# Four routing groups, routing in half steps, pads stored early, tanh on the gate product, eight row buffers

## The chip, the cores and the metric

The kernel runs on one core of a Trainium2 chip. The metric is the device time of one execution in microseconds (us), median of three runs. The core's engines each work through their own list of instructions in order and meet only at semaphores: PE (TensorE, matmuls and transposes; PEld is its weight load), DVE (VectorE), ACT (ScalarE), POOL (GpSimd, which here also issues the indirect DMAs) and SP (SyncE, which issues the plain DMAs; SPq in the profile).

## The reference, cut to what matters

Inputs are 32 batches of 128 tokens with 128 features. All is fp32.

```python
x = x + tanh(g_xattn) * xattn(layernorm(x), ctx)     # q, k, v of width 128, as 8 x 8 x 2
#   scores over the 8 positions n', separately for each of 8 positions n and 8 heads:
#   out = softmax(q k / sqrt(2)) v ; then Wo
x = x + tanh(g_ffn) * moe(layernorm(x))

def moe(x):                                    # 4096 tokens, 8 experts
    normed = layernorm(x) * gamma + beta
    probs = softmax(normed @ router_w.T)       # [4096, 8]
    top_v, top_i = top_k(probs, 2)
    gates = softmax(top_v)
    # each token: its two experts, weighted by the gates, and one shared expert
    y_e = (silu(h @ gate_e.T) * (h @ up_e.T)) @ down_e.T      # d_ff 384 (shared: 128)
```

## The kernel before, in words

The program is one long loop over slots i. In the attention stage slot i works on batch i (128 tokens, one per partition) with neighbours of it at other depths of a pipeline: x is normalised and transposed, PE makes q, k and v, DVE multiplies q by k (L950, L954), takes the maxima (L943), ACT the exponential (L767), DVE the weighted values (L938) and their sums (L939), POOL halves the weighted values by one addition (L444), PE adds up the rest (L648), DVE divides (L933, "attn"), and PE multiplies by Wo (L622). The row is then normalised again (DVE statistics, four small POOL operations L407 to L413, ACT L739) and stored beside a token number in `rows`.

Routing is done for a group of batches at once (`GROUPS`). A group of n batches ending with batch e is served at the end of DVE's work in four slots: `best` in slot e+5, `second_best` in e+6, `count_group` in e+7, `give_rows` in e+8: 5 to 7 small operations each, every one waiting for the one before. They find the two experts of each token, the token's place among all that go to that expert (PE adds up the counts, `place_pairs`), and its gates. From slot e+9 on POOL scatters the rows of the group to DRAM (`sorted_dram`, sorted by expert) by indirect DMAs, two for each batch ("halves"), as many per slot as `scatters_in(i)` says: 1, 2, 3, 2 in turn for i = 0, 1, 2, 3 mod 4 while i < 32, then 3 in slots 32 and 33, then 1.

From slot 32 (`TILE_0`) the expert stage runs: 71 tiles of 128 rows sorted by expert, tile n in slot 32+n. A table in three parts (`TABLE_GROUPS`; tiles 0 to 24, 25 to 40, 41 to 70) says from which row a tile starts and which expert it belongs to; the first part is made once batches 0 to 15 are routed, the second after batch 23, the third after batch 31. DVE makes it in four steps in the slots after `give_rows` (`count_tiles`, `add_tiles_up`, `make_table`, `keep_table`). SP reads the start of a tile from the table, waits until the row buffer (`xg`, `RING` of them) is free, which is when the scatter of the tile that used it has landed, and fetches 128 rows (L339). Before a tile of a new part it waits for that part of the table and for the scatters of its rows (`rows_out`). Before the third part it also runs `store_pads`: eight DMAs of filler rows behind each expert's last row, at places read from `pad_to`, and a wait for all of them (L320 to L326).

In slot 32+n PE has, in this order: gate and up product of tile n (L505, L506), the transpose of tile n+1's rows (L488), the transposes of `hid` of tile n-1 (L518), the down product of tile n-2 (L528). ACT has gamma and beta on tile n+1 (L772, `nTe`), tanh of the gate product of tile n (L775, which waits for the gate and the up product), the copy of tile n-1's transposed hid (L779). DVE has (tanh+1)*up (L996), the scaling of tile n-2's output by its gate (L1003, `y`), then gate*(that) (L1006, `hid`), and behind these what is due of routing and tables. POOL scatters y to DRAM (L400). Batches 24 to 31 are routed in slots 36 to 39, inside this stage; a PE instruction for it (`place_pairs`, L463; the transpose of the table, L569) stands between the gate and up products and L488. PE is kept off shared PSUM banks by waits in `bank_of_sums_free`.

At the end SP waits for all scatters, loads the two rows of every token back, POOL adds them, and DVE adds them to the shared expert's output, which PE has computed meanwhile. At the start PE runs eight bf16 matmuls (L575, `WARM`) before its first real work.

## Time and profile before

| what | us |
|---|---|
| median of three runs (lowest, highest) | 433.8 (432.25, 437.42) |
| the profiled execution, its own time | 433.98 |
| its span, first to last instruction | 432.2 |
| PE busy | 395.6 (92%) |
| DVE busy | 293.9 (68%) |
| ACT busy | 204.8 (47%) |
| POOL busy | 224.0 (52%) |
| mean granted clock of PE, as a share of the full one | 0.964 |

The shares are averages over three stages with different limits, so they say little by themselves. A row of a timeline gives the start, the duration, the engine, the line of the kernel, the operation and, in brackets, how long the engine had been idle before it and who ended that. A row of a group (page, `--lines`) gives the busy time in total, the mean duration of one in ns, and behind the bar the idle time before. [...]

### The profile page before, as it was taken

Reading aid. Unit: us, or ns where it says so; the run is one execution under the profiler, and the core shown is the slowest. Engines: PE = TensorE matmul, PEld = TensorE weight load, DVE = VectorE, ACT = ScalarE, POOL = GpSimd, SP = SyncE. Lnnn points to the kernel's source line nnn. Section 1 sums busy time; section 2 is a strip of 40 time slices with the busy share of each in tenths; the row PEclk is TensorE's granted clock in tenths of the full one; section 3 lists DMA queues with packets and bytes.
Section 4 is the critical chain, followed back from the end, with each engine's and each line's share of the span. In section 5 each row is a group of like instructions: output and inputs, shape, how many; then the busy total and the mean of one; then the engine's idle time right before and its main releaser. Section 6 shows DMA issues by size and latency. Waiting matters only on the chain.

```text
span 432.2 us, 7924 instructions
## 1 busy us (share of the span) xinstructions
PE 395.6 (92%) x2041; PEld 270.1 (62%) x2041; DVE 293.9 (68%) x762; ACT 204.8 (47%) x600; POOL 224.0 (52%) x299
## 2 busy tenths in 40 slices
PE   5999999999998999978878999999969999999994
PEld 2456766675665666655645767776656776766783
DVE  4399999999989999983558444555424444545496
ACT  2345665665665655434433444544424444444321
POOL 4145453478387877656356677743414333333381
PEclk8599999999999999997999999999969999999998
DMA  6970000001010000002112222221311112111393
GB/s 220 403 294 2 0 2 0 3 20 36 0 35 23 29 14 30 25 26 70 35 51 75 66 78 84 84 64 50 91 45 46 49 51 60 52 49 39 116 356 131
DMA packets 22120, 31.39 MB, mean 73 GB/s; under 512 B 4304, under 2 KB 15824, under 8 KB 21568
## 3 DMA queue, kind: packets, MB, share of 16 engines
q1 hardware_dynamic: 17184, 21.24, 15.0%
q0 software_dynamic: 4320, 9.38, 6.4%
q8 instruction: 21, 0.34, 0.3%
q10 hardware_dynamic: 576, 0.27, 0.3%
q14 instruction: 19, 0.16, 0.1%
HBM read 18.30 MB, written 12.57 MB: 71 GB/s over the span
## 4 chain that ended last, share of the span: by engine, by line
PE 46%; DVE 13%; issue 4%; DMA 3%; ACT 2%; SPq 1%; POOL 1%; DVEq 0%
PE bank L528 12%; PE bank L505 9%; PE bank L506 9%; PE bank L518 5%; DVE weighted L938 3%; PE bank L488 2%; PE bank L683 2%; PE bank L676 2%; PE bank L677 2%; DMA y_dram<-y,xg 1%; DVE prod L950 1%; DVE den L939 1%; PE bank L648 1%; DVE bank L954 1%; SPq L325 1%
## 5 line engine op out<-in xcount | busy, mean ns | idle before, releaser
L400 POOL DMA_INDIRECT y_dram<-y,xg x71 | 68.1, 959 | 99.3 <-DVE y L1003 99.0
L996 DVE SCALAR_TENSOR_TENSOR tanh<-tanh,bank 128x384 f32<-128x384 f32 x71 | 39.3, 554 | 97.8 <-ACT tanh L775 97.8
L772 ACT ACTIVATE nTe<-bank,columns_in 128x128 f32<-128x128 f32 x71 | 32.5, 458 | 108.3 <-PE bank L488 108.3
L385 POOL DMA_INDIRECT sorted_dram<-rows,row_to x64 | 63.3, 990 | 19.0 <-issue 16.7
L528 PE MATMUL bank<-w_dn,hidT 128*128 x426 | 65.5, 290 | 1.6 <-DVE y L1003 0.8
L528 PEld LDWEIGHTS bank<-w_dn,hidT 128*128 128x128 f32 x426 | 53.7, 193 | 10.9 <-issue 9.6
L444 POOL TENSOR_TENSOR weighted<-weighted 128x512 f32<-128x512 f32 x32 | 40.5, 1266 | 37.6 <-DVE weighted L938 37.3
L505 PE MATMUL bank<-w_gu,nTe 128*128 x142 | 59.2, 499 | 0.0
L506 PE MATMUL bank<-w_gu,nTe 128*128 x142 | 58.4, 493 | 0.0
L648 PEld LDWEIGHTS bank<-weighted,ident 128*128 128x128 f32 x256 | 34.0, 196 | 17.2 <-issue 12.9
L938 DVE TENSOR_TENSOR weighted<-bank,kv 128x1024 f32<-128x1024 f32 x32 | 38.9, 1214 | 3.1 <-ACT bank L767 3.1
L506 PEld LDWEIGHTS bank<-w_gu,nTe 128*128 128x128 f32 x142 | 27.6, 194 | 19.5 <-issue 1.2
L1006 DVE TENSOR_TENSOR hid<-bank,tanh 128x384 f32<-128x384 f32 x71 | 38.8, 547 | 0.1
L518 PE MATMUL bank<-ident,hid 128*128 128x128 f32 x213 | 36.0, 279 | 0.9 <-DVE hid L1006 0.9
L648 PE MATMUL bank<-weighted,ident 128*128 128x128 f32 x256 | 35.0, 281 | 1.2 <-POOL weighted L444 1.2
L779 ACT ACTIVATE hidT<-bank 128x384 f32<-128x384 f32 x71 | 34.9, 491 | 1.9 <-PE bank L518 1.9
L640 PE MATMUL bank<-smax,minus_ident 128*128 128x512 f32 x64 | 33.8, 610 | 1.0 <-DVE smax L943 1.0
L775 ACT ACTIVATE tanh<-bank 128x384 f32<-128x384 f32 x71 | 34.2, 481 | 1.1 <-PE bank L506 1.1
L653 PE MATMUL bank<-prod,ident 128*128 128x512 f32 x64 | 34.5, 623 | 0.0
L518 PEld LDWEIGHTS bank<-ident,hid 128*128 128x128 f32 x213 | 25.0, 143 | 12.3 <-DVE hid L1006 10.8
L704 ACT ACTIVATE attnT<-bank 128x128 f32<-128x128 f32 x32 | 8.9, 278 | 48.2 <-PE bank L590 48.2
L1003 DVE TENSOR_SCALAR y<-bank,xg 128x128 f32<-128x128 f32 x71 | 24.5, 345 | 3.9 <-PE bank L528 3.9
(170 smaller groups left out, 710.5 us busy)
## 6 DMA issues: line engine op xcount, KB each, us to landing
xg<-sorted_dram SPq DMA_DIRECT2D x71, 65.0 KB, 1.9
w_gu<-in_w_gu SPq DMA_DIRECT2D x1, 3072.0 KB, 17.6
c_all<-y_dram SPq DMA_DIRECT2D x8, 256.0 KB, 5.2
rows<-y_dram SPq DMA_DIRECT2D x8, 256.0 KB, 5.9
out<-x_all SPq DMA_DIRECT2D x8, 256.0 KB, 2.5
w_dn<-in_w_dn SPq DMA_DIRECT2D x1, 1536.0 KB, 20.8
x_all<-in_x SPq DMA_DIRECT2D x1, 1280.0 KB, 8.7
c_all<-in_ctx SPq DMA_DIRECT2D x1, 1280.0 KB, 11.2
```

What stands on the lines that cost most here:

```text
L385: pool.indirect_dma_start(sorted_dram, IndirectOffsetOnAxis(row_to[:, b, k:k + 1], 0), rows[:, b, k, :], None).then_inc(rows_out[part_of(b ...
L400: pool.indirect_dma_start(y_dram, IndirectOffsetOnAxis(xg[slot][:, ID:ID + 1].bitcast(INT32), 0), y[slot][:, :], None)\
L444: pool.tensor_tensor(weighted[s][:, 0:4, :], weighted[s][:, 0:4, :], weighted[s][:, 4:8, :], ALU.add).then_inc(folded, 1)
L505: pe.matmul(gate_ps[:, 0:F], nTe[k][:, :], w_gu_flat[:, bass.ds(experts[n] * (2 * F), F)], start=True, stop=True)
L506: pe.matmul(up_ps[:, 0:F], nTe[k][:, :], w_gu_flat[:, bass.ds(experts[n] * (2 * F) + F, F)], start=True, stop=True).then_inc(gu_ready, 1)
L518: last = pe.transpose(hidT_ps[k][:, c * 128:(c + 1) * 128], hid[k][:, c * 128:(c + 1) * 128], ident[:, :])
L528: last = pe.matmul(down_ps[:, 0:D], hidT[k][:, c * 128:(c + 1) * 128], w_dn_flat[:, bass.ds(experts[n] * (FC * D) + c * D, D)], start=(c = ...
L648: last = pe.matmul(sum_ps[:, 0:D], ident[:, :], weighted[b % 2][:, k, :], start=(k == 0), stop=(k == 3))
L779: act.activation(hidT[m % 2][:, :], hidT_ps[m % 2][:, 0:F], ACT.Copy, scale=0.5).then_inc(hidT_done, 1)
L938: dve.tensor_tensor(*weighted_of(b), ALU.mult).then_inc(weighted_done, 1)
L996: dve.scalar_tensor_tensor(tanh[n % 2][:, :], tanh[n % 2][:, :], 1.0, gu_ps[n % 2][1][:, 0:F], ALU.add, ALU.mult).then_inc(gated, 1)
L1006: dve.tensor_tensor(hid[n % 2][:, :], gu_ps[n % 2][0][:, 0:F], tanh[n % 2][:, :], ALU.mult).then_inc(hid_done, 1)
```

## The change

- `GROUPS` is four groups of 8 batches in place of five of 4, 6, 6, 8 and 8. The tables are made after the same batches (16, 24, 32), with the same tiles in each part.
- The steps of routing and of the tables are cut in two halves each. For the first three groups and the first table both halves run in one slot, as before. For the last group and the second and third table they run in slots of their own, and later: `STEPS_LATE`, `TABLE_STEPS_LATE`.
- `store_pads` is called at tile 26 (`PADS_AT`); the wait for its DMAs stays ahead of tile 41.
- `RING` is 8 in place of 6.
- The gate and the up product each have a semaphore. tanh waits for the gate product alone and stands ahead of `nTe` on ACT; on DVE `hid` stands ahead of `y`.
- `WARM` is 12 in place of 8, and `stay_busy` puts two bf16 matmuls of 512 columns behind the transpose of slots -3 to 0 and two before the score matmul of slots -2 and -1.

```diff
-GROUPS = ((0, 4), (4, 6), (10, 6), (16, 8), (24, 8))
-TABLE_GROUPS = (2, 3, 4)
+GROUPS = ((0, 8), (8, 8), (16, 8), (24, 8))
+TABLE_GROUPS = (1, 2, 3)
...
-        RING = 6
+        RING = 8
...
-        WARM = 8
+        WARM = 12
+        PADS_AT = 26
...
+        STEPS = {"best": (5, 5), "second": (6, 6), "place": 7, "exp": 7, "count": (7, 7), "counts": 8, "gates": 8, "give": (8, 8)}
+        STEPS_LATE = {"best": (5, 6), "second": (7, 8), "place": 10, "exp": 9, "count": (10, 11), "counts": 13, "gates": 13, "give": (14, 15)}
+        TABLE_STEPS = {"tiles": (9, 9), "add": (10, 10), "table": (11, 11), "turn": 12, "keep": 12}
+        TABLE_STEPS_LATE = {"tiles": (16, 17), "add": (18, 19), "table": (20, 21), "turn": 23, "keep": 24}
+        STEPS_OF = (STEPS | TABLE_STEPS, STEPS | TABLE_STEPS, STEPS | TABLE_STEPS_LATE, STEPS_LATE | TABLE_STEPS_LATE)
...
-                sp.wait_ge(spare_out, 16 * (1 + EXPERTS))
             for n in range(TILES):
                 k, j = table_of(n)
+                if n == PADS_AT:
+                    store_pads()
                 if j == 0:
                     if k == len(TABLE_GROUPS) - 1:
-                        store_pads()
+                        sp.wait_ge(spare_out, 16 * (1 + EXPERTS))
...
-                    if halves_out < TOP_K * B and slot_of(group_of(halves_out // TOP_K), 8) < i:
+                    if halves_out < TOP_K * B and slot_of(group_of(halves_out // TOP_K), "give", 1) < i:
...
-                pe.matmul(gate_ps[:, 0:F], ..., start=True, stop=True)
-                pe.matmul(up_ps[:, 0:F], ..., start=True, stop=True).then_inc(gu_ready, 1)
+                pe.matmul(gate_ps[:, 0:F], ..., start=True, stop=True).then_inc(gate_ready, 1)
+                pe.matmul(up_ps[:, 0:F], ..., start=True, stop=True).then_inc(up_ready, 1)
...
+            def stay_busy(n):
+                for _ in range(n):
+                    pe.matmul(attnT_ps[:, :].rearrange("p (a c) -> p a c", a=4), ones_bf[:, :], ones_bf[:, :].unsqueeze(1).broadcast_to([L, 4, 128]),
+                              start=True, stop=True)
...
                     pe.transpose(xnT_ps[:, 0:128], xn[b % 2][:, :], ident[:, :]).then_inc(xnT_ready, 1)
+                    if i <= 0:
+                        stay_busy(2)
...
                 b = i + 2
                 if inside(b):
+                    if i < 0:
+                        stay_busy(2)
...
+                if 0 <= n < TILES:
+                    act.wait_ge(gate_ready, n + 1)
+                    act.activation(tanh[n % 2][:, :], gu_ps[n % 2][0][:, 0:F], ACT.Tanh, scale=0.5).then_inc(tanh_done, 1)
                 m = n + 1
                 if 0 <= m < TILES:
                     act.wait_ge(xgT_ready, m + 1)
                     act.activation(nTe[m % 2][:, :], ...).then_inc(nTe_done, 1)
-                if 0 <= n < TILES:
-                    act.wait_ge(gu_ready, n + 1)
-                    act.activation(tanh[n % 2][:, :], gu_ps[n % 2][0][:, 0:F], ACT.Tanh, scale=0.5).then_inc(tanh_done, 1)
...
                     dve.wait_ge(tanh_done, n + 1)
+                    dve.wait_ge(up_ready, n + 1)
                     dve.scalar_tensor_tensor(tanh[n % 2][:, :], ...).then_inc(gated, 1)
+                if 0 <= n < TILES:
+                    dve.wait_ge(gated, n + 1)
+                    dve.tensor_tensor(hid[n % 2][:, :], ...).then_inc(hid_done, 1)
                 m = n - 2
...
                     dve.tensor_scalar(y[slot][:, :], ...).then_inc(y_done, 1)
-                if 0 <= n < TILES:
-                    dve.wait_ge(gated, n + 1)
-                    dve.tensor_tensor(hid[n % 2][:, :], ...).then_inc(hid_done, 1)
...
+                for half in (0, 1):
+                    for k in tables_at(i, "table", half):
+                        make_table(k, half)
+                    for k in tables_at(i, "add", half):
+                        add_tiles_up(half)
+                    for k in tables_at(i, "tiles", half):
+                        count_tiles(k, half)
+                    for g in groups_at(i, "give", half):
+                        give_rows(g, half)
+                    for g in groups_at(i, "count", half):
+                        count_group(g, half)
+                    for g in groups_at(i, "second", half):
+                        second_best(g, half)
+                    for g in groups_at(i, "best", half):
+                        best(g, half)
```

POOL, slots 30 to 32, the last attention slots. Before: the addition for batch 30, one scatter, the four operations of the second norm, the addition for batch 31, and the three scatters of slot 32.

```order
L444 TENSOR_TENSOR weighted<-weighted 128x512
L385 DMA sorted_dram<-rows,row_to 34688x144
L407 TENSOR_SCALAR vareps<-mv 128x2
L409 TENSOR_TENSOR rstd<-vareps,minus_half 128x2
L411 TENSOR_TENSOR mr<-mv,rstd 128x2
L413 TENSOR_SCALAR shift<-mr 128x2
L444 TENSOR_TENSOR weighted<-weighted 128x512
L385 DMA sorted_dram<-rows,row_to 34688x144 x3
```

The same place in the change (the lines are 18 further down, L462 is the addition, L403 the scatter):

```order
L462 TENSOR_TENSOR weighted<-weighted 128x512
L403 DMA sorted_dram<-rows,row_to 34688x144 x3
L425 TENSOR_SCALAR vareps<-mv 128x2
L427 TENSOR_TENSOR rstd<-vareps,minus_half 128x2
L429 TENSOR_TENSOR mr<-mv,rstd 128x2
L431 TENSOR_SCALAR shift<-mr 128x2
L462 TENSOR_TENSOR weighted<-weighted 128x512
L403 DMA sorted_dram<-rows,row_to 34688x144 x5
```

Two more scatters stand ahead of the norm and the last addition, and two of the five behind that addition (the other three belong to slot 32) are now of the second group: 32 halves, the rows of the first table, are out only with them.

DVE, the slot of `second_best` of the last group in the expert stage. Before, the whole step stands between one tile's `hid` (L1006) and the next tile's L996; PE's L463 waits for its last row, L832.

```order
L996 SCALAR_TENSOR_TENSOR tanh<-tanh,bank 128x384
L1003 TENSOR_SCALAR y<-bank,xg 128x128
L1006 TENSOR_TENSOR hid<-bank,tanh 128x384
L825 SCALAR_TENSOR_TENSOR others<-onehot,gap 128x64
L826 TENSOR_REDUCE top<-others 128x8
L828 TENSOR_TENSOR hit<-others,top 128x64
L829 TENSOR_TENSOR hit<-hit,expert_no 128x64
L830 TENSOR_REDUCE low<-hit 128x8
L831 TENSOR_TENSOR onehot<-expert_no,low 128x8x8
L832 TENSOR_TENSOR both<-onehot 128x64
```

In the change the first half of the step, one slot further on; the other four rows of it come a slot later, and PE's place matmuls two slots after those.

```order
L1038 SCALAR_TENSOR_TENSOR tanh<-tanh,bank 128x384
L1041 TENSOR_TENSOR hid<-bank,tanh 128x384
L1048 TENSOR_SCALAR y<-bank,xg 128x128
L854 SCALAR_TENSOR_TENSOR others<-onehot,gap 128x64
L855 TENSOR_REDUCE top<-others 128x8
L857 TENSOR_TENSOR hit<-others,top 128x64
```

`hid` now stands ahead of `y`, and three small rows in place of seven stand ahead of the next tile.

## Rows read from the trace of the kernel before

**Rows 1.** Windows by stage: stretch, busy PE, PEld, DVE, ACT, POOL, clock, DMA.

```profile
22.26:190.26 168.00, 158.06 (x833) 105.18 (x832) 157.11 (x388) 97.72 (x331) 102.77 (x146) 1.00 0.09 33
...
201.91:242.60 40.69, 34.29 (x186) 23.17 (x185) 25.18 (x100) 16.81 (x43) 21.11 (x23) 1.00 0.18 54
242.60:312.12 69.52, 69.52 (x380) 49.28 (x379) 34.53 (x82) 32.94 (x81) 41.24 (x43) 1.00 0.26 75
312.12:328.87 16.75, 12.66 (x57) 9.11 (x56) 5.21 (x14) 4.88 (x12) 3.83 (x4) 0.80 0.18 49
328.87:399.20 70.33, 69.53 (x376) 48.70 (x375) 34.69 (x82) 32.70 (x80) 25.89 (x27) 1.00 0.18 50
```

**Rows 2.** Timeline of DVE: L938 of batches 7, 8, 12, 14 and 18.

```profile
56.42 1.22 DVE L938 TENSOR_TENSOR weighted<-bank,kv 128x1024 f32<-128x1024 f32 x1
...
61.49 1.21 DVE L938 TENSOR_TENSOR weighted<-bank,kv 128x1024 f32<-128x1024 f32 x1
...
84.17 1.21 DVE L938 TENSOR_TENSOR weighted<-bank,kv 128x1024 f32<-128x1024 f32 x1
...
94.20 1.21 DVE L938 TENSOR_TENSOR weighted<-bank,kv 128x1024 f32<-128x1024 f32 x1
...
117.25 1.21 DVE L938 TENSOR_TENSOR weighted<-bank,kv 128x1024 f32<-128x1024 f32 x1
```

**Rows 3.** Timelines of POOL, SP and PE around the first tile.

```profile
188.25 0.99 POOL L385 DMA_INDIRECT sorted_dram<-rows,row_to  x1 [0.16 <-issue]
...
191.56 1.27 POOL L444 TENSOR_TENSOR weighted<-weighted 128x512 f32<-128x512 f32 x1 [0.66 <-DVE weighted L938]
...
191.61 6.54 SPq L339 DMA_DIRECT2D xg<-sorted_dram  x6
...
194.73 0.42 PE L488 MATMUL bank<-ident,xg 128*128 128x128 f32 x1
```

**Rows 4.** The page's row of the row scatters, and its DMA row of the fetches.

```profile
L385 POOL DMA_INDIRECT sorted_dram<-rows,row_to x64 | 63.3, 990 | 19.0 <-issue 16.7
...
xg<-sorted_dram SPq DMA_DIRECT2D x71, 65.0 KB, 1.9
```

**Rows 5.** Timeline of PE: the place matmul of the last group.

```profile
221.17 0.19 PE L463 MATMUL bank<-both,before_bf 128*128 128x64 bf16 x1 [1.41 <-DVE both L832]
```

**Rows 6.** Timeline of one tile, from its up product to its transposes.

```profile
286.50 0.81 PE L506 MATMUL bank<-w_gu,nTe 128*128 x2
...
287.45 0.46 ACT L772 ACTIVATE nTe<-bank,columns_in 128x128 f32<-128x128 f32 x1 [1.27 <-PE bank L488]
...
287.81 0.48 ACT L775 ACTIVATE tanh<-bank 128x384 f32<-128x384 f32 x1
...
288.32 0.56 DVE L996 SCALAR_TENSOR_TENSOR tanh<-tanh,bank 128x384 f32<-128x384 f32 x1 [1.21 <-ACT tanh L775]
...
288.79 0.35 DVE L1003 TENSOR_SCALAR y<-bank,xg 128x128 f32<-128x128 f32 x1
...
289.06 0.55 DVE L1006 TENSOR_TENSOR hid<-bank,tanh 128x384 f32<-128x384 f32 x1
...
289.86 0.49 PE L518 MATMUL bank<-ident,hid 128*128 128x128 f32 x3
```

**Rows 7.** Timeline of PE: L488 of tiles 9 and 10.

```profile
228.53 0.27 PE L488 MATMUL bank<-ident,xg 128*128 128x128 f32 x1
...
230.94 0.27 PE L488 MATMUL bank<-ident,xg 128*128 128x128 f32 x1
```

**Rows 8.** Timelines of SP and PE, and waits of SP, around tile 41.

```profile
308.25 4.89 SPq L325 DMA_DIRECT2D sorted_dram<-pads  x8
...
316.94 0.47 PE L488 MATMUL bank<-ident,xg 128*128 128x128 f32 x1 [4.09 <-DMA xg<-sorted_dram]
...
SPq L335 <- DMA sorted_dram<-pads: 1.2, 1, 1.2
```

**Rows 9.** Windows of the start, columns as in Rows 1.

```profile
12.00:15.40 3.40, 3.19 (x7) 1.93 (x8) 1.38 (x3) 1.49 (x6) 0.00 (x0) 0.50 0.94 376
...
18.90:22.20 3.30, 3.30 (x5) 0.90 (x3) 1.19 (x2) 0.75 (x2) 0.47 (x3) 0.50 0.98 424
```

More of the change, by code:

```diff
@@ L214, in attention_then_moe @@
         exp_summed = sem("exp_summed")
+        first_done = sem("first_done")
+        seconds_hit = sem("seconds_hit")
+        gates_given = sem("gates_given")
+        rounded = sem("rounded")
         places_picked = sem("places_picked")
@@ L536, in bank_of_sums_free @@
                     pe.wait_ge(y_done, i - TILE_0 - 2)
-                used = sum(slot_of(g, 5) < i for g in range(len(GROUPS)))
+                used = sum(slot_of(g, "best", 0) < i for g in range(len(GROUPS)))
                 if used:
                     pe.wait_ge(logits_used, used)
-                used = sum(slot_of(g, 8) < i for g in range(len(GROUPS)))
+                used = sum(slot_of(g, "give", 0) < i for g in range(len(GROUPS)))
                 if used:
                     pe.wait_ge(place_used, used)
-                used = sum(slot_of(g, 9) < i for g in TABLE_GROUPS)
+                used = sum(slot_of(g, "tiles", 0) < i for g in TABLE_GROUPS)
                 if used:
                     pe.wait_ge(counts_used, used)
-                used = sum(slot_of(g, 12) < i for g in TABLE_GROUPS)
+                used = sum(slot_of(g, "keep") < i for g in TABLE_GROUPS)
                 if used:
@@ L717, in _ @@
                     act.activation(x_all[:, col(b)], oproj_ps[:, 0:D], ACT.Copy).then_inc(x1_done, 1)
-                g = group_ending(i - 7)
-                if g is not None:
+                for g in groups_at(i, "exp"):
                     c = GROUPS[g][1]
@@ L723, in _ @@
                     act.activation(top2_exp[:, 0:c], top2[:, 0:c], ACT.Exp).then_inc(gap_exp_done, 1)
-                g = group_ending(i - 8)
-                if g is not None:
+                for g in groups_at(i, "gates"):
                     c = GROUPS[g][1]
@@ L881, in add_tiles_up @@
-            def add_tiles_up(k):
-                for j in range(3):
+                if half == 0:
+                    dve.wait_ge(first_done, g + 1)
+                    step(dve.scalar_tensor_tensor(others[:, 0:n, :], first, -1e30, gap[:, 0:n, :], ALU.mult, ALU.add))
+                    dve.tensor_reduce(top2[:, 0:n], others[:, 0:n, :], AX.X, ALU.max).then_inc(gaps_done, 1)
+                    dve.wait_ge(gaps_done, g + 1)
+                    dve.tensor_tensor(hit[:, 0:n, :], others[:, 0:n, :], over_e(top2[:, 0:n], n), ALU.is_equal).then_inc(seconds_hit, 1)
+                else:
+                    dve.wait_ge(seconds_hit, g + 1)
+                    step(dve.tensor_tensor(hit[:, 0:n, :], hit[:, 0:n, :], expert, ALU.mult))
+                    step(dve.tensor_reduce(low[:, 0:n], hit[:, 0:n, :], AX.X, ALU.min))
+                    step(dve.tensor_tensor(second, expert, over_e(low[:, 0:n], n), ALU.is_equal))
+                    dve.tensor_tensor(both[:, 0:n, :], first, second, ALU.add).then_inc(both_done, 1)
@@ new lines, in count_group @@
+            def count_group(g, half):
+                n = GROUPS[g][1]
+                if half == 0:
+                    dve.wait_ge(both_done, g + 1)
+                    dve.wait_ge(gap_exp_done, g + 1)
+                    dve.tensor_reduce(exp_sum[:, 0:n], gap_exp[:, 0:n, :], AX.X, ALU.add).then_inc(exp_summed, 1)
+                    step(dve.tensor_reduce(group_sum[:, :], both[:, 0:n, :].rearrange("p c e -> p e c"), AX.X, ALU.add))
+                    dve.tensor_tensor(seen[(g + 1) % 2][:, :], seen[g % 2][:, :], group_sum[:, :], ALU.add).then_inc(seen_done, 1)
+                else:
+                    dve.wait_ge(exp_summed, g + 1)
+                    step(dve.reciprocal(exp_rsum[:, 0:n], exp_sum[:, 0:n]))
+                    dve.scalar_tensor_tensor(p_gap[:, 0:n], top2_exp[:, 0:n], -1.0, exp_rsum[:, 0:n], ALU.add, ALU.mult).then_inc(p_gap_done, 1)
```

205 lines of the change are left out of this document (91 added, 114 removed).

## The prediction

> **What bounds the kernel now.** I read the windows by stage first. In the attention stage DVE is busy 157.1 of 168.0 us and PE 158.1 [rows 1]; one slot without routing takes 61.49 - 56.42 = 5.07 us, and slots whose only addition is DVE's routing take more [rows 2], so DVE's list sets the pace there. In the expert stage PE does: in the steady stretches it is busy all the time (69.52 of 69.52 us, 69.53 of 70.33) and DVE half of it [rows 1]. Between hid of tile 0 and of tile 12, where the last eight batches are routed and two tables made, PE is busy only 34.3 of 40.7 us, and in the stretch of tile 41 12.7 of 16.75 us at a clock of 0.80 [rows 1]. The chain of one tile then says why steady tiles take what they take [rows 6]. Per tile: 69.52/27 = 2.57 us (tiles 12 to 39), 70.33/27 = 2.60 us (43 to 70) [rows 1].
>
> **Steady tiles.** PE's up product starts at 286.50; nTe of the next tile runs on ACT at 287.45, tanh behind it at 287.81, L996 at 288.32, y at 288.79, hid at 289.06, and PE's transposes of that hid at 289.86, 3.36 us after the up product [rows 6]. The transposes release, over the following products, the up product two tiles on; the shortest tile, between two long ones, is 230.94 - 228.53 = 2.41 us [rows 7]. So PE needs some 2.41 us a tile for itself and the chain through ACT and DVE holds it at 2.6. In the change tanh can start when the gate product is done, so it is over about when the up product ends (286.50 + 0.81 = 287.31), and neither nTe nor y stands in the chain: L996 and hid alone, 2 x 0.55 us, and the 0.25 us from hid's end to PE give 288.7 in place of 289.86. y comes behind hid, 0.55 us later against L996, which nothing waits for before the next down product. PE then sets the pace. Bounds of a tile: 2.41 (PE alone) and 2.60 (nothing gained). I take 2.45, near the first because it was seen whenever the chain had slack. For 54 tiles: 69.52 + 70.33 - 54 x 2.45 = 7.6 us less; bounds 0 and 9.7.
>
> **Routing beside the tiles.** Now PE stands 1.41 us for the place matmuls [rows 5], and it stands likewise for the counts and two tables; the twelve tiles take 40.7 us in place of 12 x 2.57 = 30.9. In the change each PE instruction of routing comes two or more slots after the DVE rows that feed it, and DVE has at most seven small rows more in a slot, where it has about 1.1 us to spare. One slot (39, tiles of the second table and the second half of `second_best`) has some 0.7 us too much for DVE; the shorter chain covers it. What stays is PE's own: the transposes and logits of the last four batches in the first tiles. I give those four tiles 0.5 us more each: 12 x 2.45 + 2.0 = 31.4, and 0.4 for PE's place, counts and table instructions: 31.8. Less by 8.9 us. Bounds: 5 (half of the waits stay, as waits on other semaphores) and 10.7.
>
> **Pads early, eight buffers.** Now SP spends 4.89 us on eight pad DMAs, waits 1.2 us for them, and PE stands 4.09 us for tile 41; then its clock is half for some tiles (0.80 in this stretch) [rows 8, 1]. The four tiles take 16.75 us; at 2.45 they would take 9.8: 7.0 us less, if no stall comes in its place at tile 26. There SP spends the 4.89 us too, without the 1.2, and the ring is two tiles longer (4.9 us): the stall of 4.09 becomes 4.09 - 1.2 - 4.9 = -2.0, so it is covered with 2 us to spare. POOL takes part of that: with a row scatter and a y scatter per tile it needs 2 x (0.99 + 0.26) = 2.50 us [rows 4], 0.05 more than PE, for the sixteen tiles 15 to 30: 0.6 us at tile 26. The value is 7.0; bounds 0 (the stall only moves) and 7.4. Behind the pads on SP's list are the fetches 26 and on; PE waits for them. [...]
>
> **Fewer groups.** Slots 8 to 11 (group of 4) take 84.17 - 61.49 = 22.68 us, 2.40 more than 4 x 5.07; slots 14 to 17 (6) 23.05, 2.77 more [rows 2]. By the same step a group of 8 costs 3.1. The change removes 2.40 and 2.77 before slot 18, adds one of 3.1, and the group in slots 20 to 23 grows from 6 to 8 (+0.3): 1.8 us less. Bounds 0 and 5.
>
> **The way into the expert stage.** This is what the change costs. The last scatter of the first table's rows starts at 188.25 and the first fetch at 191.61, 3.36 us later; its data land 1.9 us on, at 193.5, and PE uses them at 194.73, without a wait [rows 3, 4]. With groups of 8 the second group's sixteen scatters start only in slot 24 and end in slot 31, behind the addition for batch 31. POOL: two more scatters before the norm are 2 x 1.25 = 2.5 us; the addition had 0.66 to spare, so it comes at 191.56 + 1.9 = 193.4 and ends at 194.7 (PE's sums with it, which delays nothing more than tile 0 does). Then two scatters, the last starting at 196.1, the fetch at 196.1 + 3.36 = 199.5, the data at 201.4, and PE, whose list has L488 of tile 0 ahead of the rest of the attention of batch 31, stands until then: 6.7 us later than 194.73. PE's clock is low here before and after, over a similar amount of work. Bounds 3 (the DMAs land faster with POOL's list shorter) and 10 (the clock stays low for longer after the wait). I take 6.7.
>
> **The start.** Twelve warm-up matmuls end near 6 us, before PE is wanted (DVE's bias parts come at 6.9). Then ten more of 512 columns: the first pair fills a wait, the rest stand ahead of needed work. In 12.0 to 15.4 PE was busy 3.19 of 3.40 us and the clock stayed at 0.50; it was 3.30 of 3.30 busy from 18.9 to 22.2 and rose after that [rows 9]. If the filled waits make it rise near 15.4, 7 us earlier, up to 3.4 us of PE time are won, less 1.3 to 2.5 us for the fillers, and DVE takes over as the bound: -1.0. If it rises no earlier, +3.0. [...] The full windows before the rise speak for the fillers, so I take -1.0.
>
> **Sum.** -1.0 (start) - 1.8 (groups) + 6.7 (first tile) - 8.9 (tiles 0 to 12) - 7.6 (steady tiles) - 7.0 (tile 41) = -19.6. Against the profiled execution, 433.98, that is 414.4 us; it stands 0.2 above the median of the runs. The end of the kernel (33 us after hid of tile 70) does not change.
>
> **Rivals.**
> - PE is held by its own instruction stream, not by hid: the tile stays at 2.57 to 2.60 in spite of the earlier tanh. For it: tiles alternate between 2.5 and 2.6, and the shortest was seen only beside long ones [rows 7]. Against: the 3.36 us from up product to transposes fit two tiles of 2.6 exactly [rows 6]. Then the steady term is 0 and the terms of tiles 0 to 12 and 41 shrink by 16 x 0.13 = 2: 424. Chance 0.20.
> - The pads starve PE at tile 26: the cover of 2 us is less than POOL's and the ring's lag, PE stands for a few us and its clock falls as at tile 41. Then the 7.0 are not won: 421. Chance 0.12.
> - The first tile costs little, because the scatters of slots 30 and 31 find POOL free sooner: the term is 3 and not 6.7: 410.7. Chance 0.13.
> - The change does not do what it says at the start: the clock rises when it did, and the fillers cost 3: 418.4. This lies in the forecast's range and I count it there.
> - Slower: after the long wait for tile 0 PE's clock stays at half through the first tiles, because their waits (for nTe, logits, xhat) keep PE from ever being full. A half-speed tile costs about 2.3 us more (2 x 2.45 against 2.45); nine of them eat the whole gain and eleven make the kernel slower by over 1%, near 439. For it: after tile 41's wait of 4.09 the stretch of four tiles still ran at 0.80 [rows 8, 1]. Against: the same rows, since within four tiles it was over, and PE's first tiles have no more waits than before. Chance 0.04, and 0.05 for one that comes out at no change (five to nine slow tiles, 430 to 435).
>
> **Numbers.** The forecast, 414.4 with 411 to 420 around it, has 0.46. The range takes in the cheap first tile and the two rivals of 421 and 424 and leaves out the slow clock: 409 to 425. About 1% (4.3 us) is what a measurement of this kernel can tell from no change. Faster by over 1%: 0.91 (the first four cases); within: 0.05; slower: 0.04.
>
> **What would show it.** In the changed profile: hid starts right behind L996, and L1041 of one tile to the next is 2.45 us; no PE wait for `both` or `table`; no PE wait of microseconds at tile 41 nor at 26; one PE wait of about 5 us for the first xg, the first fetch some 8 us after what is now 191.6 (less what DVE gained); the clock at 1.00 before 20 us. A tile time of 2.57 would break the largest sure-looking term; a wait at tile 0 over 10 us, or a clock of 0.50 for more than 15 us in all of the expert stage, would break the sum.

## The result, and the profile after

The changed kernel takes 412.6 us in the median (411.2 to 416.4, four runs), beside 433.1 us (432.3 to 437.4) for the kernel before on the same chip. The ratio is 0.952 with a 95% interval of 0.945 to 0.959. The forecast was 414.4 with a range of 409 to 425. The profiled execution, the fastest of the four, took 411.22 us with a span of 409.4.

The windows of the changed kernel are cut at the start of these instructions: the product of the weighted values (L979, before L938) of the first batch and of batch 31, then hid (L1041, before L1006) of tiles 0, 12, 39, 43 and 70. Those of the kernel before [rows 1] are cut alike, but for the first cut: they begin at 22.26, and its first product started at 21.01. Columns: stretch, its length, busy PE, PEld, DVE, ACT, POOL (each with its number of instructions), granted clock of PE as a share of the full one, share of the DMA engines, GB/s.

```profile
0.00:16.90 16.90, 13.81 (x49) 6.17 (x50) 8.18 (x33) 7.02 (x22) 6.60 (x26) 1.00 0.78 277
16.90:185.17 168.27, 159.90 (x836) 106.49 (x834) 155.34 (x365) 97.52 (x328) 98.53 (x142) 0.99 0.12 44
185.17:202.80 17.63, 9.21 (x33) 6.27 (x33) 6.62 (x17) 4.39 (x12) 10.26 (x17) 0.61 0.21 56
202.80:234.14 31.34, 30.65 (x177) 22.36 (x177) 21.45 (x68) 17.83 (x43) 20.95 (x22) 1.00 0.23 68
234.14:301.17 67.03, 66.49 (x385) 49.77 (x385) 41.43 (x112) 36.11 (x83) 42.10 (x44) 1.00 0.28 82
301.17:310.77 9.60, 9.60 (x58) 7.29 (x57) 5.48 (x12) 5.32 (x13) 3.83 (x4) 1.00 0.21 59
310.77:375.55 64.78, 64.78 (x380) 49.17 (x379) 37.00 (x82) 35.63 (x81) 25.86 (x27) 1.00 0.18 53
375.55:409.40 33.85, 25.13 (x146) 20.78 (x144) 22.16 (x52) 8.06 (x19) 15.24 (x19) 0.96 0.56 194
```

PE is now busy 64.78 of 64.78 us in the last stretch of tiles: a tile takes 2.40 us, and that is PE's own work. The stretch that became much longer is the third: PE works 9.2 of 17.6 us in it, at a clock of 0.61. The whole account, in us, from the two profiled executions, with the attention counted from the start of the first product to that of the last, as in every run below:

| stretch | before | after | difference | forecast |
|---|---|---|---|---|
| start to first product | 21.0 | 16.9 | -4.1 | -1.0 |
| attention, batches 0 to 31 | 169.3 | 168.3 | -1.0 | -1.8 |
| batch 31 to hid of tile 0 | 11.7 | 17.6 | +6.0 | +6.7 |
| tiles 0 to 12 | 40.7 | 31.3 | -9.4 | -8.9 |
| tiles 12 to 39, 43 to 70 | 139.9 | 131.8 | -8.0 | -7.6 |
| tiles 39 to 43 | 16.8 | 9.6 | -7.2 | -7.0 |
| end | 33.0 | 33.9 | +0.9 | 0 |
| sum | | | -22.8 | -19.6 |

The timelines of POOL, SP and PE of the changed kernel around the first tile, which answer to [rows 3] (start, duration, engine and line, operation, and in brackets the idle time before it and what ended it):

```profile
188.28 1.25 POOL L462 TENSOR_TENSOR weighted<-weighted 128x512 f32<-128x512 f32 x1
189.71 1.13 POOL L403 DMA_INDIRECT sorted_dram<-rows,row_to  x1 [0.18 <-issue]
191.15 0.96 POOL L403 DMA_INDIRECT sorted_dram<-rows,row_to  x1 [0.30 <-issue]
...
194.49 4.82 SPq L357 DMA_DIRECT2D xg<-sorted_dram  x5
...
189.59 2.07 PE L673 MATMUL bank<-weighted,ident 128*128 128x128 f32 x8 [2.23 <-POOL weighted L462]
196.47 0.47 PE L506 MATMUL bank<-ident,xg 128*128 128x128 f32 x1 [4.81 <-DMA xg<-sorted_dram]
```

Two scatters of the first table stand behind the last addition on POOL, the fetch starts 3.34 us behind the second (before 3.36), and PE stands 4.81 us for its data, after 2.23 us for the addition. The work before the last product now comes 190.26 - 185.17 = 5.09 us earlier and the first fetch 2.88 us later (194.49 against 191.61), so the fetch lost 7.97 us.

One steady tile in the changed kernel, which answers to [rows 6] (same columns):

```profile
268.48 0.81 PE L524 MATMUL bank<-w_gu,nTe 128*128 x2
268.68 0.49 ACT L796 ACTIVATE tanh<-bank 128x384 f32<-128x384 f32 x1 [0.81 <-PE bank L523]
...
269.40 0.56 DVE L1038 SCALAR_TENSOR_TENSOR tanh<-tanh,bank 128x384 f32<-128x384 f32 x1 [0.99 <-PE bank L524]
...
269.99 0.56 DVE L1041 TENSOR_TENSOR hid<-bank,tanh 128x384 f32<-128x384 f32 x1
...
270.46 0.34 DVE L1048 TENSOR_SCALAR y<-bank,xg 128x128 f32<-128x128 f32 x1
```

tanh runs while PE is in the up product (268.48 to 269.29), L1038 follows the up product by 0.11 us, and hid is done at 270.55, 2.07 us after the up product began; before it was 289.61 - 286.50 = 3.11 us.

### The profile page after: what moved, and what is told of

The parts are those of the page before. It is cut to its first block, busy times and chain, and to the rows that moved or that the text cites. A ratio compares the mean times of both kernels' runs of the same rounds, so it can differ in the third digit from the quotient of the medians.

```text
span 409.4 us, 7971 instructions
## 1 busy us (share of the span) xinstructions
PE 379.6 (93%) x2056; PEld 268.3 (66%) x2056; DVE 297.7 (73%) x738; ACT 211.9 (52%) x597; POOL 223.4 (55%) x299
## 4 chain that ended last, share of the span: by engine, by line
PE 48%; DVE 13%; issue 3%; POOL 2%; DMA 1%; ACT 1%; SPq 0%; DVEq 0%
PE bank L546 12%; PE bank L523 11%; PE bank L524 11%; PE bank L536 6%; DVE weighted L979 2%; PE bank L506 2%; DVE prod L991 1%; PE bank L710 1%; DVE bank L995 1%; DVE den L980 1%; PE bank L704 1%; PE bank L703 1%; POOL sorted_dram L403 1%; POOL weighted L462 1%; DVE rden L999 1%
## 5 line engine op out<-in xcount | busy, mean ns | idle before, releaser
L1038 DVE SCALAR_TENSOR_TENSOR tanh<-tanh,bank 128x384 f32<-128x384 f32 x71 | 39.3, 554 | 61.9 <-PE bank L524 61.8
L403 POOL DMA_INDIRECT sorted_dram<-rows,row_to x64 | 63.0, 985 | 17.2 <-issue 17.2
L546 PE MATMUL bank<-w_dn,hidT 128*128 x426 | 59.9, 277 | 1.3 <-DVE y L1048 0.8
L462 POOL TENSOR_TENSOR weighted<-weighted 128x512 f32<-128x512 f32 x32 | 40.4, 1263 | 36.2 <-DVE weighted L979 36.0
L523 PE MATMUL bank<-w_gu,nTe 128*128 x142 | 58.5, 494 | 0.0
L524 PE MATMUL bank<-w_gu,nTe 128*128 x142 | 57.8, 489 | 0.0
L673 PEld LDWEIGHTS bank<-weighted,ident 128*128 128x128 f32 x256 | 34.6, 199 | 19.3 <-issue 13.2
L1041 DVE TENSOR_TENSOR hid<-bank,tanh 128x384 f32<-128x384 f32 x71 | 39.6, 557 | 2.5
L979 DVE TENSOR_TENSOR weighted<-bank,kv 128x1024 f32<-128x1024 f32 x32 | 38.9, 1215 | 1.2 <-ACT bank L792 1.2
L536 PE MATMUL bank<-ident,hid 128*128 128x128 f32 x213 | 35.0, 273 | 0.3 <-DVE hid L1041 0.3
L804 ACT ACTIVATE hidT<-bank 128x384 f32<-128x384 f32 x71 | 34.1, 481 | 1.5 <-PE bank L536 1.5
L665 PE MATMUL bank<-smax,minus_ident 128*128 128x512 f32 x64 | 33.9, 612 | 1.1 <-DVE smax L984 1.1
L680 PE MATMUL bank<-prod,ident 128*128 128x512 f32 x64 | 32.8, 593 | 0.0
```

The lines of the kernel that those rows point to most:

```text
L403: pool.indirect_dma_start(sorted_dram, IndirectOffsetOnAxis(row_to[:, b, k:k + 1], 0), rows[:, b, k, :], None).then_inc(rows_out[part_of(b ...
L462: pool.tensor_tensor(weighted[s][:, 0:4, :], weighted[s][:, 0:4, :], weighted[s][:, 4:8, :], ALU.add).then_inc(folded, 1)
L523: pe.matmul(gate_ps[:, 0:F], nTe[k][:, :], w_gu_flat[:, bass.ds(experts[n] * (2 * F), F)], start=True, stop=True).then_inc(gate_ready, 1)
L524: pe.matmul(up_ps[:, 0:F], nTe[k][:, :], w_gu_flat[:, bass.ds(experts[n] * (2 * F) + F, F)], start=True, stop=True).then_inc(up_ready, 1)
L536: last = pe.transpose(hidT_ps[k][:, c * 128:(c + 1) * 128], hid[k][:, c * 128:(c + 1) * 128], ident[:, :])
L546: last = pe.matmul(down_ps[:, 0:D], hidT[k][:, c * 128:(c + 1) * 128], w_dn_flat[:, bass.ds(experts[n] * (FC * D) + c * D, D)], start=(c = ...
```

## The experiments

Each run is told by the stretches of its profile, as above. The time is the median of its runs, and the ratio is to the kernel before, run beside it on the same chip, with the 95% interval.

### What groups of 8 cost, and where it is

**Five groups again.**

```diff
-GROUPS = ((0, 8), (8, 8), (16, 8), (24, 8))
+GROUPS = ((0, 4), (4, 6), (10, 6), (16, 8), (24, 8))
-TABLE_GROUPS = (1, 2, 3)
+TABLE_GROUPS = (2, 3, 4)
```

(with the short steps for the one more early group)

> The changed kernel with the five groups of before (4, 6, 6, 8, 8), all else as changed. Theory: the wait of PE for the first tile (4.8 us, and 2.2 us for the addition of batch 31 on POOL) comes from the sixteen scatters of the second group of 8 ending in slot 31. With five groups they end in slot 30: the wait is gone, and from L979 of batch 31 to hid of tile 0 it takes 11.7 us in place of 17.6; the attention stage gets 1.0 to 1.8 us longer. Kernel 407 to 409 us. Rival: the wait is made by something else that the change does to the first fetch (the longer ring, the queue): then 413 to 414 us and a wait of some 5 us stays.

Measured: 406.5 us, ratio 0.941 [0.929, 0.953]. Batch 31 to hid(0) takes 10.69 us in place of 17.6, the attention 169.95 in place of 168.27; all tiles take what they take in the change. So the four groups cost 6.9 us in the one stretch and give back 1.7 in the other.

**Scatters one slot earlier.** Four slots in turn take 2, 2, 3, 2 scatters, not 1, 2, 3, 2, so that those of the first table end in slot 30 and not in slot 31.

```diff
-return (1, 2, 3, 2)[i % 4]
+return (2, 2, 3, 2)[i % 4]
```

> The changed kernel with 2, 2, 3, 2 scatters a slot in place of 1, 2, 3, 2, so that the sixteen of the second group end in slot 30. Theory as in e1: the wait of 4.8 us for the first tile goes, but POOL's addition for batch 31 stays late (PE waits 2.2 us for it), as three scatters stand ahead of it in slot 30 still. From L979 of batch 31 to hid of tile 0 13 to 14 us in place of 17.6; kernel 408 to 409.5. Rival: POOL is full in slots 16 to 31 and two more scatters make its additions late there, some 0.7 us in two slots: 410 to 411.

Measured: 407.2 us, ratio 0.945 [0.931, 0.960]; batch 31 to hid(0) 12.9 us. PE of this run, the same two instructions:

```profile
190.79 2.08 PE L673 MATMUL bank<-weighted,ident 128*128 128x128 f32 x8 [2.33 <-POOL weighted L462]
192.66 0.42 PE L506 MATMUL bank<-ident,xg 128*128 128x128 f32 x1
```

The wait for the first rows is gone and the wait for POOL's addition stays: the first is made by scatters behind the addition, the second by scatters ahead of it.

### The chain of a tile, the routing beside the tiles

**The old order on ACT and DVE** in the changed kernel:

(shortened)

```diff
 # ACT
-if 0 <= n < TILES: act.wait_ge(gate_ready, n + 1); tanh
 nTe
+if 0 <= n < TILES: act.wait_ge(up_ready, n + 1); tanh
 # DVE
-hid
 y
+hid
```

> The changed kernel with tanh behind nTe and waiting for both products, and y ahead of hid, as before. Theory: the chain from the up product to PE's transposes is 3.36 us again and a tile takes 2.55 to 2.60 us in place of 2.40; over 67 tiles 10 to 13 us, kernel 423 to 426. Rival: PE's tile of 2.4 comes from the longer ring (SP's fetches were late by a hair in every tile): then the tile stays at 2.40 and the kernel at 412 to 414.

Measured: 425.2 us, ratio 0.984 [0.971, 0.997]. Tiles 12 to 39 take 71.49, 43 to 70 68.90 (2.55 a tile), tiles 0 to 12 35.13, 39 to 43 10.23, and batch 31 to hid(0) 19.05. Without the new order the change would have given a third of its gain.

**The routing not spread** (every group takes its steps as the early groups do):

```diff
-STEPS_OF = (STEPS | TABLE_STEPS, STEPS | TABLE_STEPS, STEPS | TABLE_STEPS_LATE, STEPS_LATE | TABLE_STEPS_LATE)
+STEPS_OF = (STEPS | TABLE_STEPS, STEPS | TABLE_STEPS, STEPS | TABLE_STEPS, STEPS | TABLE_STEPS)
```

> The changed kernel with routing and tables of the last groups in the slots of before (5 to 12 after the group), all else as changed. Theory: PE waits for DVE's routing again; from hid of tile 0 to hid of tile 12 it takes 38 to 40.5 us in place of 31.3, and the later tiles lose their four small extra gaps of 0.3 to 0.9 us; kernel 417 to 419. Rival: the earlier hid alone had taken the waits away, and spreading is worth less than 3 us: 413 to 415.

Measured: 416.1 us, ratio 0.962 [0.950, 0.975]. Tiles 0 to 12 take 36.77 us (+5.4) and 12 to 39 65.70 (-1.3): spreading is worth 4.1 us in these two stretches and 3.5 between the medians, less than expected. The stretch that took 40.7 before takes 36.8 without any spreading, so part of the old surplus in it goes without spreading, by the shorter chain: in the kernel before with the new order alone (below) it takes 37.2. Tiles 12 to 39 hold no routing here, and they still stand 0.9 us over 27 x 2.40: the fetch of tile 26 starts behind the pads at 269.93, and PE waits for it.

```profile
271.91 0.33 PE L506 MATMUL bank<-ident,xg 128*128 128x128 f32 x1 [0.42 <-DMA xg<-sorted_dram]
```

### Pads and buffers, apart

**Pads at 41 again, eight buffers kept.**

```diff
-PADS_AT = 26
+PADS_AT = 41
```

> The changed kernel with the pads at tile 41 as before, eight buffers. Theory: SP spends 4.0 us on the issues and 1.2 us on the wait for them, about 7 us between fetches 40 and 41; the lead of eight buffers is 7.5 us at that place, of which 1.9 are the transfer: PE stands 0 to 1.5 us at tile 41, the clock holds, kernel 412.5 to 414.5. Rival: the place of the pads carries the gain of the stage: a stall of 4 us and a low clock, 419 to 420.

Measured: 412.0 us, ratio 0.946 [0.939, 0.953]; tiles 39 to 43 take 9.59 us, without a stall. SP and PE of this run around tile 41:

```profile
296.02 3.98 SPq L342 DMA_DIRECT2D sorted_dram<-pads  x8
302.00 7.70 SPq L357 DMA_DIRECT2D xg<-sorted_dram  x6
...
305.01 0.27 PE L506 MATMUL bank<-ident,xg 128*128 128x128 f32 x1
```

The fetch starts 3.0 us ahead of its use; the median fetch of this run lands in 1.8.

**Six buffers, pads at 26.**

```diff
-RING = 8
+RING = 6
```

> The changed kernel with six row buffers, pads at tile 26. Theory: with two tiles less of lead (now 8 us from fetch to use at a tile of 2.40, then 3.2) the 5.9 us that SP needs between fetches 25 and 26 leave tile 26 without data: PE stands 2 to 3 us there, its clock may fall, and the kernel takes 415 to 418. Rival: only the early pads mattered and the ring is spare: 412 to 413.5.

Measured: 422.1 us, ratio 0.974 [0.967, 0.980], slower than expected. Tiles 39 to 43 take 10.07 us, but tiles 12 to 39 lose 4.7 us and 43 to 70 lose 3.2. Its windows of tiles 12 to 39 and 43 to 70, and the row of its waits (engine, line, what it waited for, us in total, times, longest):

```profile
236.20:307.97 71.77, 68.26 (x382) 49.11 (x381) 41.80 (x112) 35.88 (x82) 42.11 (x44) 1.00 0.27 76
...
318.05:386.06 68.01, 67.24 (x380) 48.93 (x379) 37.55 (x82) 35.61 (x81) 25.86 (x27) 1.00 0.19 52
...
PEld bank L506 <- DMA xg<-sorted_dram: 15.1, 12, 5.0
```

PE is no longer full: its weight loads wait twelve times for rows, with the first tile's wait among them, and once in the changed kernel. Tiles 43 to 70 are not all slower. From one hid to the next, the five steps behind tiles 45, 51, 57, 63 and 69, every sixth, take 2.88 to 3.27 us, and all the others but one (2.53) take 2.40, as with eight buffers. Part of the 4.7 us is the stall of tile 41 in a new place. PE stands for tile 26, behind the pads:

```profile
271.93 0.33 PE L506 MATMUL bank<-ident,xg 128*128 128x128 f32 x1 [1.75 <-DMA xg<-sorted_dram]
```

From hid of tile 25 to that of 26 it takes 4.65 us. The fetch of tile 26, on the chain of this run (start, us, what), landed in 1.82 us, though it was issued right behind the pads:

```profile
270.06 1.82 DMA xg<-sorted_dram
```

The chain behind another wait, from one scatter of y to the next (start, us, what):

```profile
251.10 0.95 POOL y_dram L418
...
253.62 2.22 DMA y_dram<-y,xg
...
256.00 3.49 DMA xg<-sorted_dram
...
259.54 0.33 PE bank L506
...
261.16 0.36 DVE y L1048
...
261.78 2.24 DMA y_dram<-y,xg
```

A buffer is free when its y has been scattered (2.2 us), and the fetch into it that follows takes 3.5 us here; PE takes the tile at once. In the slot in which PE transposes the rows of tile k it makes the down product of tile k-3, so with six buffers one way round, 261.78 - 253.62 = 8.16 us, moves three tiles on: 2.72 us a tile. By the same count it would be 2.2 with the median fetch of 1.9 us, and 1.6 with eight buffers, which move five tiles on (both estimates from these rows). By these estimates six buffers are enough until a fetch or a scatter lands late, as the one of 3.49 us here, behind which PE stood.

**Both back.** `RING = 6` and `PADS_AT = 41`.

> Six buffers and the pads at tile 41, as both were before, all else as changed. Theory: the stall of before comes back, a little longer as a tile takes 2.40 now: PE stands 4 to 5 us at tile 41, the clock falls, tiles 39 to 43 take 16.5 us in place of 9.6; kernel 419 to 420.5. Rival: the chain through tanh had a part in that stall and it is 2 us at most now: 415.

Measured: 425.8 us, ratio 0.981 [0.973, 0.989]. That is 5 us more than expected, and 4.0 of it are what six buffers cost elsewhere: 2.8 us in tiles 12 to 39 (69.80) and 1.2 in 43 to 70 (66.00). The stall is back: tiles 39 to 43 take 17.5 us, and the clock was at 0.50 from 311.4 for 6.8 us. The longer ring alone removes it (9.59). The pads at 26 alone take it from this stretch (10.07), but leave the wait of 1.75 us at tile 26. Beside the longer ring the early pads add nothing.

**Eight buffers in the kernel before**, nothing else changed (`RING = 6` to `RING = 8`).

> The kernel before with eight row buffers, nothing else changed. Theory: the chain through tanh, nTe and y holds the tile at 2.55 to 2.6 us with any ring, so steady tiles gain little (tiles 43 to 70 69 to 70 us in place of 70.3); the ring covers the pads at tile 41, tiles 39 to 43 take 10.3 to 11 in place of 16.7. Kernel 426 to 428. Rival: the ring carries the steady tiles also with the old chain: 420 to 423.

Measured: 427.8 us, ratio 0.986 [0.983, 0.989]. Tiles 39 to 43 take 10.27 us, 12 to 39 69.03, 43 to 70 69.06: the stall goes, the pace stays. The row of its waits says what holds PE (columns as for the six buffers):

```profile
PEld bank L518 <- DVE hid L1006: 13.8, 55, 1.1
```

**The new order alone in the kernel before**: the reverse of the diff of the old order above, with six buffers and pads at 41.

> The kernel before with the new chain alone (tanh at the gate product and ahead of nTe, hid ahead of y), six buffers, pads at 41, routing as before. Theory: a tile takes 2.40 us between late fetches, with six buffers tiles 43 to 70 take 66 to 68 us in place of 70.3, tiles 0 to 12 37 to 38 in place of 40.7, and the stall at tile 41 stays (17 us for tiles 39 to 43). Kernel 424 to 427. Rival: without the ring the chain gives nothing, as each tile waits for its fetch: 431 to 434.

Measured: 427.1 us, ratio 0.981 [0.974, 0.988]. Tiles 12 to 39 take 68.65 us, 43 to 70 68.83, 39 to 43 17.87.

```profile
326.24:395.07 68.83, 66.94 (x380) 48.87 (x379) 37.45 (x81) 35.69 (x81) 25.87 (x27) 1.00 0.19 52
...
PE bank L489 <- DMA xg<-sorted_dram: 8.9, 9, 5.3
```

Now PE waits for rows, not for hid (5.3 of these 8.9 us are the stall of tile 41). The steady tiles (12 to 39 and 43 to 70, together 139.9 us before) take 138.1 with the ring alone and 137.5 with the order alone, and with both 65.70 + 64.77 = 130.5 (the run without spreading, which has no routing in them). The two gains alone sum to 4.1, together they are 9.4: each limit hid the other.

### The start

**No filling matmuls, eight warm-up matmuls as before.**

```diff
-WARM = 12
+WARM = 8
-if i <= 0: stay_busy(2)
-if i < 0: stay_busy(2)
```

> The changed kernel with eight warm-up matmuls and no stay_busy, as before. Theory: the clock stays low until some 22 us as before, L979 of batch 0 starts near 21.0 in place of 16.9 to 19.6 us, and the kernel takes 415 to 417. Rival: the clock of the start depends on when the kernel happens to start more than on the fillers: L979 of batch 0 between 17 and 21, the kernel 412 to 415.

Measured: 415.2 us, ratio 0.958 [0.951, 0.965], beside 412.6 with the fillers, and 21.1 us to the first product. A window of the start of this run, and then the same window of the changed kernel, which answers to [rows 9]:

```profile
12.00:15.40 3.40, 3.06 (x7) 1.93 (x8) 1.38 (x3) 1.63 (x7) 0.00 (x0) 0.50 0.94 370
```

```profile
12.00:15.40 3.40, 3.40 (x16) 1.92 (x15) 2.15 (x5) 1.62 (x6) 0.42 (x2) 1.00 0.96 380
```

With the fillers PE is busy 3.40 of 3.40 us there and the granted clock is 1.00; without them PE is busy 3.06 and the clock is 0.50. A full PE did not always go with 1.00. The same window of the run without spreading, which has the fillers too:

```profile
12.00:15.40 3.40, 3.40 (x9) 1.67 (x8) 1.38 (x3) 1.55 (x7) 0.00 (x0) 0.50 0.97 376
```

There the clock fell from 1.00 to 0.50 at 8.6 and rose to 1.00 at 15.4. All profiles together give the order: the longer the clock stayed low near the start (at 0.50, here and below), the later the first product came.

| kernels | clock low, from 7.8 to 10.5 on, for | first product at |
|---|---|---|
| fillers (the change and two runs) | 0 us | 16.9 to 17.1 |
| fillers (three runs) | 3.4 us | 18.5 to 18.6 |
| fillers (four runs) | 6.8 us | 19.3 to 19.9 |
| no fillers (three) | 13.7 us | 21.0 to 21.1 |

So the fillers gain 1.1 to 4.2 us. The warm-up matmuls are over by 6.5 us, before any of these falls, so that the low time is at most half as long with fillers speaks for the fillers; whether the clock falls at all may hang on the warm-up, and that was not tried apart.

A fourth profile without fillers, the new order alone in the kernel before, has its first product at 21.0 and 1.00 as its clock for all of this stretch, but its matmuls are as long as those of the run without fillers at 0.50, where this operation takes 1.06 us at 13.36. PE of the new order alone, and of the changed kernel, the same operation:

```profile
13.18 1.06 PE L637 MATMUL bank<-wqkv_sb,c_all 128*128 128x256 f32 x2
```

```profile
14.79 0.60 PE L661 MATMUL bank<-wqkv_sb,c_all 128*128 128x256 f32 x2
```

At 22.48 it takes 0.60 us in the new order alone as well. By its durations this profile had a slow stretch as the other three without fillers had, which its record of the clock does not show, and its first product fits theirs.

### Two ways on

**The routing instructions of PE behind the tile's transposes.** In the change a slot's routing instruction stands ahead of `tile_in`.

```diff
-routing(i)
 if -1 <= n < TILES - 1: tile_in(n + 1)
+routing(i)
```

> The changed kernel with PE's routing instructions of the expert stage behind the transpose of the next tile instead of ahead of it. Theory: the four tiles with such an instruction take 0.65 to 0.9 us more than 2.40 because PE's sequencer comes late to the register load and transpose behind it; with these ahead, each loses 0.2 to 0.3 only, tiles 12 to 39 take 65.5 in place of 67.0, tiles 0 to 12 30.6 in place of 31.4; kernel 1.5 to 2.5 us less. Rival: the waits of the routing instruction itself cost the time wherever it stands: no difference.

Measured: 410.2 us, ratio 0.944 [0.941, 0.947]. Tiles 12 to 39 take 65.19 in place of 67.03. PE of the changed kernel in one such tile, and then of this run:

```profile
238.06 0.81 PE L524 MATMUL bank<-w_gu,nTe 128*128 x2
238.70 0.27 PE L592 MATMUL bank<-ident,table 128*2 128x128 f32 x1
239.27 0.30 PE L506 MATMUL bank<-ident,xg 128*128 128x128 f32 x1 [0.29 <-issue]
...
241.38 0.81 PE L524 MATMUL bank<-w_gu,nTe 128*128 x2
```

```profile
239.67 0.81 PE L524 MATMUL bank<-w_gu,nTe 128*128 x2
240.31 0.27 PE L506 MATMUL bank<-ident,xg 128*128 128x128 f32 x1
240.42 0.27 PE L592 MATMUL bank<-ident,table 128*2 128x128 f32 x1
...
242.19 0.81 PE L524 MATMUL bank<-w_gu,nTe 128*128 x2
```

3.32 us from up product to up product in the first, 2.52 in the second: an instruction of 0.27 us cost 0.92 over a tile of 2.40, and costs 0.12 behind the transposes (0.12 to 0.27 in the four tiles that have one). Tiles 0 to 12 took 32.85 us in this profile, since the clock stayed low for 20.5 us from 188.0 (13.7 in the changed kernel); over these tiles it was 0.92 in the mean, there 1.00.

**That, and scatters that end ahead of the norm.** The scatters of slots 24 on go (2, 3, 2, 2).

```diff
-return (1, 2, 3, 2)[i % 4]
+return ((2, 3, 2, 2) if i >= 24 else (1, 2, 3, 2))[i % 4]
```

> e11 and 2, 3, 2, 2 scatters a slot from slot 24 on (groups of 8 as changed): sixteen are out with slot 30, which has two and not three of them. Theory: the wait for the first tile goes as in e2, and POOL's addition for batch 31 is less late (PE waits under 1 us for it, not 2.3): from L979 of batch 31 to hid of tile 0 11.5 to 12.5 us; attention 167 to 168 us. Kernel 403 to 406, the fastest so far. Rival: POOL is late in slots 25 and 29 (three scatters and the norm) and the attention stage gets 1 us longer or more: 406 to 407.

Measured: 403.7 us (400.9 to 405.8), ratio 0.931 [0.927, 0.935], the fastest of all. POOL, SP and PE around its first tile:

```profile
182.12 0.98 POOL L403 DMA_INDIRECT sorted_dram<-rows,row_to  x1 [0.16 <-issue]
183.41 0.96 POOL L403 DMA_INDIRECT sorted_dram<-rows,row_to  x1 [0.30 <-issue]
...
186.96 1.26 POOL L462 TENSOR_TENSOR weighted<-weighted 128x512 f32<-128x512 f32 x1 [0.94 <-DVE weighted L979]
...
186.73 4.98 SPq L357 DMA_DIRECT2D xg<-sorted_dram  x5
...
188.28 1.95 PE L673 MATMUL bank<-weighted,ident 128*128 128x128 f32 x8 [0.38 <-POOL weighted L462]
190.02 0.42 PE L506 MATMUL bank<-ident,xg 128*128 128x128 f32 x1
```

Two scatters of the first table are left in slot 30. They are over before the norm, and none stands behind the addition, which waits for DVE and not for POOL's list. Of PE's two waits 0.38 us is left, and batch 31 to hid(0) takes 10.70 us, as with five groups, while the attention (168.6 us) keeps what the four groups gave it.

## Why the prediction was right, step by step

- **What bounds it, and the sum.** Every term came out with the forecast's sign, the first tile's and the three of the tiles within 0.7 us each, and the end, put at 0, at +0.9. The sum missed by 3.2 us, of which 3.1 are the start. That is for the profiled execution; the median, 412.6, is 1.8 below the forecast. Of the rivals, PE's own stream at 2.57 to 2.60 is refuted: a tile is 2.40 us. So are the pads that starve PE at tile 26 (no wait there), the cheap first tile (+6.0, not +3), the start that gains nothing, and the clock that stays low through the first tiles (over tiles 0 to 12 it was 1.00 in the mean, with PE busy 30.65 of 31.34 us, and 0.92 or more in every run).
- **The way into the expert stage** was right in its steps: the fetch lost 8.0 us (forecast: 8, less what DVE gained), the wait was 4.81 (about 5), and the two experiments with other scatters took it away. The addition, which the forecast put 1.9 us later, came 1.8 later against DVE's last product, and PE stood 2.2 us for it.
- **The start** is the term that was mis-sized: -4.1 in this profile against -1.0. The step that failed is that the clock would "rise near 15.4": in this profile it was at 1.00 all the way to the first product. The price of the fillers was not the error (twelve in the trace, ten of them ahead of the first product). In the run without spreading the clock did rise at 15.4, and its first product came at 19.6, a gain of 1.4. So 4.1 is the upper end of what the start gives, 1.1 to 4.2, and three of the ten profiles with fillers, that of the changed kernel among them, have the clock at 1.00 up to it. The forecast's other case, a clock that rises no earlier and +3.0, did not come: with the fillers the clock near the start was low for 6.8 us at most, without them for 13.7.
- **Steady tiles.** -8.0 against -7.6, at 2.40 a tile and not 2.45 (54 x 2.40 = 129.6, and 2.2 us for routing, below). The size was right, the reason given for it half. The forecast had the chain through ACT and DVE as the only holder of the pace. The old order costs 4.1 us in tiles 43 to 70, but the order alone gave the kernel before only 2.4 us of 9.4: with six buffers the tiles are 2.55 in the mean as well, by stalls for rows. "PE then sets the pace" came true only because the ring grew in the same change, and the forecast counted the ring at tile 41 alone. That the size came out is luck to that extent.
- **Pads early, eight buffers.** -7.2 against -7.0, and no stall at tile 26: the eight pad DMAs took 3.98 us there (4.89 before), and the next fetch started at 262.30, 4.43 us ahead of PE's use at 266.73; with 1.9 us to land (the median before; 1.8 in this run) that is 2.5 us of cover. The forecast had 2.0 less 0.6. The place behind the pads did not make a fetch land late: with six buffers the fetch right behind them landed in 1.82 us, where the median is 1.9. The cover isn't always 2.5 us: in the run without spreading that fetch started only 1.98 us ahead of PE's use, and PE waited 0.42. The forecast costed the two edits as one. Apart, the pads at 26 are worth nothing beside eight buffers (412.0 with them at 41, against 412.6; the ratios are 0.946 and 0.952, with intervals that overlap).
- **Tiles 0 to 12.** -9.4 against -8.9; PE has no wait for `both` or `table`. Its small part was wrong: PE's place, counts and table instructions were put at 0.4 us in all, and four of them make tiles of 3.05 to 3.32 in place of 2.40, 0.65 to 0.9 each. Three of these (behind hid of tiles 12, 14 and 22) are the 2.2 us by which tiles 12 to 39 stand over 27 x 2.40, and the fourth stands behind tile 9. Their price is not their 0.27 us but where they stand: behind `tile_in` they cost 0.12 in the tile shown.
- **Fewer groups.** -1.0 against -1.8. Five groups gave 169.95, so the four are worth 1.7 here; both had one fall of the clock to 0.50 in it, for 3.4 us (the changed kernel from 92.4, the five groups from 105.8). In the six profiles of kernels with groups of 8 and no such fall the stretch takes 166.9 to 167.1, which would make the term -2.2 to -2.4. Why the clock fell there in some executions was not tried.
- **The end** took 32.3 to 34.1 us across the runs and 33.0 before; +0.9 is within what it varies by.

Left open: the clock falls from 1.00 to 0.50 on the way into the expert stage in all profiles but one (the kernel before with eight buffers), in the changed kernel at 188.0, while PE waits for the addition and 3.7 us before its wait for the first rows. Where PE waits for those rows, the clock stays low for 13.7 us in some executions and for 17.1 or 20.5 in others (31.3 against 32.9 us for tiles 0 to 12); where PE does not, for 6.8 or 10.2. Why it differs between like executions was not tried. Nor is it shown why some fetches land in 2.8 to 3.6 us, and some scatters of y in 3.6 to 4.1, in place of 1.9 and 2.2. Tiles 43 to 70 with six buffers took 68.0 us in one run, with four such fetches on its chain there (3.38, 3.08, 3.03 and 2.80 us), and 66.0 in the other, with one such scatter (3.68).

## What to carry to other kernels

Two limits lay close together here, the chain of a tile and the way round of its buffer (2.56 us a tile with eight buffers and the old order, 2.55 with six and the new), and a change to either alone gave little, 1.8 and 2.4 us of 9.4. So when one is shortened, ask in the same step for the next one, here the ring. When work is packed into larger groups, look at what the last group leaves behind on the queue that the next stage needs: here three indirect scatters ahead of one addition and two behind it cost some 7 us. Without the two behind, 4.7 came back, and with two ahead of it in place of three, all of it. An instruction of a side job was priced here by its place, 0.92 us ahead of `tile_in` and 0.12 behind it: put it behind what the main chain issues next, and measure.

## What the runs showed of the hardware

- The granted clock near the start: in three profiles (the kernel before, that with eight buffers, and the changed one without fillers) PE was busy 3.06 to 3.19 us of 12.00 to 15.40, and the clock was at 0.50 for 13.7 us from near 8 us on. In seven with useless matmuls in the short gaps it was at 0.50 for 3.4 or 6.8 us, in three with them for none. The first product came by up to 4.2 us earlier with them.
- A matmul of 0.27 us (L592) ahead of a transpose cost PE 0.92 us in the tile shown, with 0.29 us marked as issue; directly behind the transpose, in the run made for it, 0.12.
- The record of the clock and the durations disagree in one profile: the same two matmuls took 1.06 us at 13.18 with the new order alone in the kernel before and 0.60 at 14.79 in the changed kernel, both at 1.00 by the record.
- The fetches of the rows, 65.0 KB each, land in 1.8 or 1.9 us in the median, but with six buffers those on the chain took up to 3.49 us (pads at 26) and 3.58 (the new order alone), and a scatter of y 4.14 (both back) where 2.2 is the median. With eight buffers the changed kernel stood for no rows behind the first.
